# An audio tower on one core: in the second stage, the frequency transform is taken ahead of the query product

## The chip, the cores and the metric

The kernel runs on one core of one Trainium2 chip. The metric is the device time in microseconds (us) of the whole program. A core has five engines that work side by side, each through its own queue in order, and that meet by semaphores: TensorE (PE in the profile; its weight loads are PEld), VectorE (DVE), ScalarE (ACT), GpSimd (POOL) and SyncE (SP), whose queue issues the transfers.

## The reference

Sixty-four items, each 375 tokens of 128 features, pass through five layers, all in float32. The change touches the end of the first layer and the second one. Cut to these:

```python
    Z = _layernorm(Z, g2, b2)          # end of the first layer: 247 tokens left
    return Z @ Wf + bf                 # h

def _L0_attn_ref(x, W, b):             # x is _layernorm(h)
    q = x @ W + b
    q_fft = jnp.fft.rfft(q, axis=1)
    corr_time = jnp.fft.irfft(q_fft * jnp.conj(q_fft), n=T, axis=1)
    corr = corr_time.mean(axis=-1)
    _, delays = jax.lax.top_k(corr, topk)
    ... # q rolled by each of the delays, and the mean of these
    return context + x
h = h + _L0_attn_ref(_layernorm(h), W, b)
```

A layer with experts, a self-attention and a second layer with experts follow; no line of them changes.

## The kernel before

All items stay in on-chip memory between the stages. Each stage is a software pipeline over the 64 items: a function `phase_x(t, r)` on every engine's queue says what the engine does in step t, for items that lag t by a fixed number of steps. `begin` writes the first steps out, `cruise` loops over four steps at a time, `finish` writes the tail, and `meet` interleaves the tail of one stage with the lead of the next. What an engine does in a step stands in the order of its function; nothing reorders it at run time.

Tokens lie in C = 2 chunks of P = 124 rows (247 tokens and one row of padding), and NF = 124 frequencies are kept. TensorE's float32 products show as two MATMUL records each (transposes as one).

The first stage (`phase_a`) is the first layer up to its residual sum; it also carries, in its first steps, one-time work on weights: `linear()`, `recentre()`, `means()` and `modulation()` on VectorE, with partners on TensorE. The second stage (`phase_b`) does this per item, in short names that are used throughout:

- VectorE `measure` and `condense` (L1223, L1231): mean and variance of `h`; GpSimd `root_and_bias` (L464 to L469): the scale and bias of the norm, with a power function at L467.
- ScalarE `normalise` (L958, two instructions): y; TensorE T1 (L712): y transposed; ScalarE L1018: copy with gain g2 and bias b2 applied per feature; TensorE H (L684): times Wf; VectorE L1320: plus bf, from PSUM.
- VectorE measures and condenses that; GpSimd `root` (L456, L458, again a power function); VectorE `normalise` (L1239, two instructions): x.
- TensorE T2 (L720): x transposed; ScalarE L1025: copied out; TensorE Q (L693, 4 records): times Wa; VectorE L1334: plus ba; TensorE F (L703, 8 records): the cosine and sine sums over tokens.
- ScalarE L1030 copies the spectrum into `spectra`, L1033 squares and sums it; GpSimd L505 stores the sum in `power`. VectorE L1310 adds h and x back into `h`.

Between the second and third stage stands a short single computation on all 64 power columns, which picks the delays.

Each buffer of the second stage has two copies and each PSUM bank one user, so most instructions also wait until the reader of the item before (or two before) is done. Such waits are written `wait(engine, semaphore, b)`, and waits for data `engine.wait_ge(semaphore, b + 1)`.

## Time and profile before

| what | value |
|---|---|
| time, median of 3 runs | 1835.27 us (1833.9 to 1835.52) |
| profiled execution: its own time | 1830.92 us |
| profiled execution: its span | 1829.1 us |
| mean granted TensorE clock | 0.975 |
| busy share: PE, PEld, DVE, ACT, POOL | 88, 73, 80, 55, 58% |
| first stage ends, second begins (they overlap) | about 435 to 460 us |
| second stage ends | about 668 us |

The profiled execution is one single run, 4.35 us below the median, of which 1.8 us lie around its span. The page gives shares over the whole program, in which stages with different limits are mixed; the second stage, some 210 us of 1829, has to be read from the timeline. In a timeline a row is one instruction or several like ones merged, with its start, its length and, in brackets, how long the engine had been idle before it and who released it. Records of one engine can overlap by about a tenth of a microsecond, so the distance between two starts, and not the length, is what an instruction takes of its engine.

### The profile page before, as it was taken

Reading aid. Unit: us, or ns where it says so; the run is one execution under the profiler, and the core shown is the slowest. Engines: PE = TensorE matmul, PEld = TensorE weight load, DVE = VectorE, ACT = ScalarE, POOL = GpSimd, SP = SyncE. Lnnn points to the kernel's source line nnn. Section 1 sums busy time; section 2 is a strip of 40 time slices with the busy share of each in tenths; the row PEclk is TensorE's granted clock in tenths of the full one; section 3 lists DMA queues with packets and bytes.
Section 4 is the critical chain, followed back from the end, with each engine's and each line's share of the span. In section 5 each row is a group of like instructions: output and inputs, shape, how many; then the busy total and the mean of one; then the engine's idle time right before and its main releaser. Section 6 shows DMA issues by size and latency. Waiting matters only on the chain.

```text
span 1829.1 us, 42943 instructions
## 1 busy us (share of the span) xinstructions
PE 1613.9 (88%) x10511; PEld 1333.5 (73%) x10511; DVE 1457.5 (80%) x5747; ACT 1012.9 (55%) x2626; POOL 1064.3 (58%) x1937
## 2 busy tenths in 40 slices
PE   5999999998888879999998888882699999999997
PEld 4999999998776665555555477772588888888886
DVE  4999999997888858999999899999666666666652
ACT  1656555555677746677676677771444444444441
POOL 2766677775677736777777766660644444444430
PEclk8999999999999989999999999995899999999999
DMA  3210111110000000000000000000000000000000
GB/s 84 87 29 29 29 30 31 30 31 5 1 0 0 0 1 1 0 0 0 0 0 0 1 1 0 0 0 0 1 13 17 17 14 16 17 14 17 16 15 26
DMA packets 49788, 26.16 MB, mean 14 GB/s; under 512 B 3109, under 2 KB 49225, under 8 KB 49738
## 3 DMA queue, kind: packets, MB, share of 16 engines
q1 hardware_dynamic: 48680, 25.21, 4.8%
q8 instruction: 22, 0.36, 0.1%
q10 hardware_dynamic: 1058, 0.36, 0.1%
q14 instruction: 28, 0.23, 0.0%
HBM read 17.47 MB, written 8.09 MB: 14 GB/s over the span
## 4 chain that ended last, share of the span: by engine, by line
PE 60%; DVE 24%; issue 9%; ACT 5%; DVEq 1%; POOL 1%; DMA 0%; ACTq 0%; POOLq 0%
PE bank L918 6%; PE bank L615 6%; PE bank L647 6%; PE bank L893 6%; PE bank L907 4%; PE bank L760 4%; PE bank L885 4%; PE bank L633 3%; PE bank L637 3%; DVE E_xl L1619 3%; PE bank L929 3%; PE bank L657 3%; ACT narrow L1058 3%; PE bank L767 2%; DVE wide L1223 2%
## 5 line engine op out<-in xcount | busy, mean ns | idle before, releaser
L553 POOL TENSOR_TENSOR narrow<-E_P,gates 124x488 f32<-124x488 f32 x128 | 126.1, 1006 | 178.2 <-PE bank L929 178.2
L1058 ACT ACTIVATE narrow<-bank,narrow 124x128 f32<-124x128 f32 x512 | 146.2, 374 | 110.4 <-PE bank L767 110.4
L1649 DVE TENSOR_SCALAR wide<-bank,cols 128x244 f32<-128x244 f32 x128 | 60.4, 472 | 153.6 <-PE bank L893 153.6
L458 POOL TENSOR_TENSOR narrow<-narrow,mhalf 124x2 f32<-124x2 f32 (+1 forms) x192 | 165.3, 861 | 15.0
L1134 ACT ACTIVATE narrow<-bank,cols 128x244 f32<-128x244 f32 x256 | 104.7, 460 | 116.9 <-PE bank L885 116.9
L760 PE MATMUL bank<-wx,narrow 128*124 128x512 f32 x256 | 127.9, 622 | 26.3 <-DVE wvo L1463 26.3
L456 POOL TENSOR_TENSOR narrow<-narrow,epsilon 124x2 f32<-124x2 f32 (+1 forms) x192 | 63.1, 329 | 150.3 <-DVE narrow L1231 147.7
L647 PEld LDWEIGHTS bank<-wide 128*124 128x124 f32 x1024 | 122.1, 188 | 32.8 <-issue 29.3
L1153 ACT COPY wide<-bank 122x496 f32<-122x496 f32 x128 | 67.2, 575 | 125.4 <-PE bank L929 125.4
L487 POOL TENSOR_TENSOR wide<-wide,narrow 124x512 f32<-124x512 f32 x128 | 130.4, 1040 | 10.2 <-DVE narrow L1281 10.2
L893 PE MATMUL bank<-narrow,w 128*128 128x244 f32 x512 | 129.7, 376 | 2.6 <-DVE wide L1649 2.6
L615 PE MATMUL bank<-wide 128*124 128x128 f32 x1024 | 123.2, 274 | 4.2 <-DVE wx L1217 4.2
L885 PE MATMUL bank<-wide,w 128*128 128x244 f32 x512 | 126.8, 371 | 0.0
L918 PEld LDWEIGHTS bank<-narrow,wide 122*124 122x124 f32 x1024 | 121.5, 187 | 6.2 <-DVE narrow L1630 4.1
L647 PE MATMUL bank<-wide 128*124 128x128 f32 x1024 | 123.2, 274 | 3.0 <-ACT wide L970 3.0
L918 PE MATMUL bank<-narrow,wide 122*124 122x128 f32 x1024 | 122.8, 273 | 3.1 <-DVE narrow L1630 3.1
L615 PEld LDWEIGHTS bank<-wide 128*124 128x124 f32 x1024 | 117.2, 188 | 5.7 <-DVE wx L1217 5.1
L767 PE MATMUL bank<-wx,narrow 128*124 128x512 f32 x256 | 120.7, 594 | 0.0
L521 POOL TENSOR_TENSOR narrow<-narrow 124x512 f32<-124x512 f32 x64 | 81.3, 1270 | 46.7 <-ACT narrow L1058 45.2
L476 POOL TENSOR_TENSOR h<-wide,g1row 124x256 f32 (+1 forms) x64 | 46.8, 732 | 100.0 <-DVE wide L1239 100.0
L1463 DVE SCALAR_TENSOR_TENSOR wvo<-bank,narrow,wvo 124x128 f32<-124x128 f32 x384 | 104.2, 335 | 0.0
L885 PEld LDWEIGHTS bank<-wide,w 128*128 128x128 f32 x512 | 92.9, 191 | 8.7
(226 smaller groups left out, 4707.4 us busy)
## 6 DMA issues: line engine op xcount, KB each, us to landing
wide<-in_x_dram SPq DMA_DIRECT2D x64, 64.0 KB
wide<-in_x_dram SPq DMA_DIRECT2D x64, 62.0 KB
out_dram<-h SPq DMA_DIRECT2D x64, 62.0 KB
wide<-in_x_dram SPq DMA_DIRECT2D x64, 61.5 KB
out_dram<-h SPq DMA_DIRECT2D x64, 61.5 KB
w<-in_L_ffn_W_dram SPq DMA_DIRECT2D x1, 1024.0 KB
wide<-in_L_ffn_beta_w_dram SPq DMA_DIRECT2D x1, 512.0 KB
wx<-in_L_ffn_expert_w_dram SPq DMA_DIRECT2D x1, 512.0 KB
```

What stands on the lines that cost most here:

```text
L458: nc.gpsimd.tensor_tensor(rstd, ve, mhalf[0:ve.shape[0], 0:ve.shape[1]], ALU.pow).then_inc(r_sem, 1)
L487: nc.gpsimd.tensor_tensor(A_A[s][c], A_A[s][c], A_rc[s][:, c, :].unsqueeze(2).broadcast_to([P, H, KV]), ALU.mult).then_inc(a_An, 1)
L553: nc.gpsimd.tensor_tensor(E_PG[0][:, c], E_P[s][:, c, :, :], gate.unsqueeze(2).broadcast_to([P, E, K]), ALU.mult).then_inc(e_PG, 1)
L615: last = mm(bank[5 + c][0:P, i * KV:(i + 1) * KV], A_xT[s][:, KV + c * P:KV + (c + 1) * P], A_G[s][:, i, :], start=True, stop=True)
L647: last = mm(bank[2][0:P, c * D:(c + 1) * D], A_AT[s][:, c, i, :], A_V[(r - 5) % 4][:, i, :], start=(i == 0), stop=(i == H - 1))
L760: mm(bank[3 + 2 * c][0:P, :], C_xT[(r - 4) % 4][:, c * P:(c + 1) * P], wx[:, 0:E // 2, :].rearrange("p e d -> p (e d)"), start=True, stop= ...
L767: mm(bank[4 + 2 * c][0:P, :], C_xT[(r - 4) % 4][:, c * P:(c + 1) * P], wx[:, E // 2:E, :].rearrange("p e d -> p (e d)"), start=True, stop= ...
L885: last = mm(bank[3 + k][:, f * Q4 * K:(f + 1) * Q4 * K], w1[:, e0 + k, f * D:(f + 1) * D], E_xe[qs][:, e0 + k].rearrange("p b k -> p (b k) ...
L893: last = mm(bank[5][:, 0:Q4 * K], w2[:, e0 + k, f, :], E_hm[k][:, f, :], start=(f == 0), stop=(f == FC - 1))
L918: last = mm(bank[7][0:P, c * D:(c + 1) * D], E_PT[(r - 9) % 8][:, c, k, :], E_v[:, k, :], start=(k == 0), stop=(k == NB - 1))
L1058: last = fn(C_t[:, c, e, :], bank[4 + 2 * c][0:P, e * D:(e + 1) * D], ACT.Copy, scale=C_c[s][:, c, E // 2 + e:E // 2 + e + 1])
L1134: fn(E_hm[k][:, f, :], bank[3 + k][:, f * Q4 * K:(f + 1) * Q4 * K], ACT.Gelu, bias=b1col[:, e0 + k, f:f + 1], scale=1.0).then_inc(e_hm, 1)
```

## The change

In the second stage four things are altered.

1. The transform is linear, so F(x Wa + ba) = (F x) Wa + (F 1) ba. The kernel now transforms x itself: x, as it stands, is the stationary operand, and cosines and sines together (248 columns) are the moving one. So the result comes out with features on the partitions, which is what the product with Wa wants. The transpose T2, its copy, and the addition of ba on VectorE go; a copy of the transformed item (`B_fT`, 248 columns, as T2's copy had) takes the copy's place, and ba enters by a product with one row (`dcrow`, which holds T at frequency zero and zeros else). F and Q change places.
2. The gain g2 and bias b2 of the norm are folded into `wf` and `bfrow` once, in the first stage. ScalarE's L1018 becomes a plain copy.
3. The pipeline of the second stage has one step more: each step of the chain from T1 onwards lags by one more, and `finish` writes seven steps in place of six.
4. The order inside a step: TensorE H, T1, F, Q in place of H, Q, F, T1, T2; ScalarE has the copy of yT ahead of `normalise`, and the copies of F and Q behind; VectorE has `normalise` of x ahead of the last `condense`, for an item that was condensed in the step before.

In the first steps of the first stage `linear()` is moved from step 1 to step 0, and the folding adds to TensorE one product and to VectorE five small instructions. Two transfers go to ScalarE's queue under a semaphore of their own (`w_wf`), and the wait for all weights (`w_main`) is taken from the start of the second stage to its step 5 on TensorE.

Cut to what matters:

```diff
@@ pipeline of the second stage on TensorE
-                b = t - 2
+                b = t - 3
                 if is_live(b, N):
                     pe.wait_ge(b_ynT, b + 1)
                     wait(pe, b_h, b)
                     for c in range(C):
                         last = mm(bank[3][0:P, c * D:(c + 1) * D], B_ynT[s][:, c * P:(c + 1) * P], wf[:, :],
                                   start=True, stop=True)
                     last.then_inc(b_H, 1)
-                b = t - 4
-                    pe.wait_ge(b_xT, b + 1)
-                    wait(pe, b_q, b)
-                    for c in range(C):
-                        last = mm(bank[5][0:P, c * D:(c + 1) * D], B_xT[s][:, c * P:(c + 1) * P], wa[:, :],
-                                  start=True, stop=True)
-                    last.then_inc(b_Q, 1)
-                b = t - 5
-                    pe.wait_ge(b_q, b + 1)
-                    wait(pe, b_pw, b)
-                    for k in range(2):
-                        for c in range(C):
-                            last = mm(bank[6][0:NF, k * D:(k + 1) * D], fwd[:, k, c, :], B_q[s][:, c, :],
-                                      start=(c == 0), stop=(c == C - 1))
-                    last.then_inc(b_F, 1)
-                b = t - 1
+                b = t - 2
                     pe.wait_ge(b_yn, b + 1)
                     wait(pe, b_ynT, b)
                     for c in range(C):
                         last = tr(bank[0][:, c * P:(c + 1) * P], B_yn[s][:, c, :], ident[0:P, 0:P])
                     last.then_inc(b_T, 1)
-                b = t - 3
+                b = t - 5
                     pe.wait_ge(b_x, b + 1)
-                    wait(pe, b_xT, b)
-                    for c in range(C):
-                        last = tr(bank[4][:, c * P:(c + 1) * P], B_x[s][:, c, :], ident[0:P, 0:P])
-                    last.then_inc(b_T2, 1)
+                    wait(pe, b_fT, b)
+                    for c in range(C):
+                        last = mm(bank[4][:, 0:2 * NF], B_x[s][:, c, :], fwd[:, :, c, :], start=(c == 0), stop=(c == C - 1))
+                    last.then_inc(b_F, 1)
+                b = t - 6
+                    pe.wait_ge(b_fT, b + 1)
+                    wait(pe, b_pw, b)
+                    mm(bank[5][0:NF, 0:D], B_fT[s][:, 0:NF], wa[:, :], start=True, stop=False)
+                    mm(bank[5][0:NF, 0:D], dcrow[:, :], barow[:, :], start=False, stop=True)
+                    mm(bank[5][0:NF, D:2 * D], B_fT[s][:, NF:2 * NF], wa[:, :], start=True, stop=True).then_inc(b_Q, 1)
@@ ScalarE
-                    fn(B_ynT[s], bank[0][:, 0:TP], ACT.Identity, bias=cols[:, 3:4], scale=cols[:, 2:3])\
-                        .then_inc(b_ynT, 1)
+                    copy(B_ynT[s], bank[0][:, 0:TP]).then_inc(b_ynT, 1)
@@ VectorE, one-time work in the first stage
+            def feed():
+                dve.wait_ge(w_wf, 32)
+                v.tensor_copy(b2wide, cols[:, 3:4].broadcast_to([D, P])).then_inc(p_wf, 1)
+                v.memset(dcrow[:, :], 0.0).then_inc(p_wf, 1)
...
             def modulation():
                 dve.wait_ge(p_mm, 3)
+                v.tensor_scalar(wf[:, :], wf[:, :], cols[:, 2:3], None, ALU.mult).then_inc(p_wf, 1)
+                v.tensor_tensor(bfrow[:, :], bfrow[:, :], bank[6][0:P, 2 * D:3 * D], ALU.add).then_inc(p_wf, 1)
+                dve.wait_ge(p_wf, 2)
+                v.memset(dcrow[:, 0:1], float(T)).then_inc(p_wf, 1)
...
+                if isinstance(t, int) and t == 0:
+                    linear()
                 if isinstance(t, int) and t == 1:
-                    linear()
                     recentre()
                     means()
+                    feed()
@@ VectorE, second stage
-                    v.tensor_tensor(B_q[s], bank[5][0:P, 0:C * D].rearrange("p (c d) -> p c d", c=C),
-                                    barow[:, :].unsqueeze(1).broadcast_to([P, C, D]), ALU.add).then_inc(b_q, 1)
@@ all engines
-            finish(N, U, TAIL, phase_b)
+            finish(N, U, TAIL + 1, phase_b)
```

How this moves instructions is best seen in one step of the loop. TensorE, one full step inside the second stage's loop before (line numbers of the kernel before; `narrow` holds the stage's small buffers, `bank` is PSUM; in brackets the semaphores it waits for):

```order
L684 MATMUL bank<-wf,narrow 124x128 [waits b_h,b_ynT]
L684 MATMUL bank<-wf,narrow 124x128
L693 MATMUL bank<-wa,narrow 124x128 [waits b_q,b_xT]
L693 MATMUL bank<-wa,narrow 124x128
L703 MATMUL bank<-narrow,fwd 124x128 [waits b_pw,b_q]
L703 MATMUL bank<-narrow,fwd 124x128 x3
L709 REGISTER_ALU
L712 MATMUL bank<-ident,narrow 128x124 [waits b_ynT,b_yn]
L712 MATMUL bank<-ident,narrow 128x124
```

and the same place now (line numbers of the changed kernel: L689 is H, L698 T1, L706 F, L713 to L715 Q with the bias row):

```order
L689 MATMUL bank<-wf,narrow 124x128 [waits b_h,b_ynT]
L689 MATMUL bank<-wf,narrow 124x128
L698 MATMUL bank<-ident,narrow 128x124 [waits b_ynT,b_yn]
L698 MATMUL bank<-ident,narrow 128x124
L706 MATMUL bank<-fwd,narrow 128x248 [waits b_fT,b_x]
L706 MATMUL bank<-fwd,narrow 128x248
L713 MATMUL bank<-wa,narrow 124x128 [waits b_pw,b_fT]
L714 MATMUL bank<-barow,dcrow 124x128
L715 MATMUL bank<-wa,narrow 124x128
```

Before, T2 (L720, two more rows) closed the step. Now nothing in a step of TensorE waits for a VectorE result of the same step. VectorE, one step before, from the addition of bf on:

```order
L1320 TENSOR_TENSOR narrow<-bank,bfrow 124x256 [waits b_res,b_H,b_ve]
L36 REGISTER_ALU
L1231 BN_AGGR narrow<-narrow 124x2 [waits b_bn,c_set]
L1231 BN_AGGR narrow<-narrow 124x2
L1223 BN_STATS narrow<-narrow 124x6 [waits b_h,c_set]
L1223 BN_STATS narrow<-narrow 124x6
L27 REGISTER_ALU [waits b_Q]
L1334 TENSOR_TENSOR narrow<-bank,barow 124x256 [waits b_F]
L1231 BN_AGGR narrow<-narrow 124x2 [waits b_bn2,c_set]
L1231 BN_AGGR narrow<-narrow 124x2
L1236 REGISTER_ALU [waits b_res,b_T2]
L1239 TENSOR_SCALAR narrow<-narrow 124x128 [waits b_rstd2]
```

and now (L1323 is the addition of bf, L1234 `condense`, L1226 `measure`, L1242 `normalise`, L1314 the residual sum of the next step):

```order
L1323 TENSOR_TENSOR narrow<-bank,bfrow 124x256 [waits b_res,b_H]
L36 REGISTER_ALU
L1234 BN_AGGR narrow<-narrow 124x2 [waits b_bn,c_set]
L1234 BN_AGGR narrow<-narrow 124x2
L1226 BN_STATS narrow<-narrow 124x6 [waits b_h,c_set]
L1226 BN_STATS narrow<-narrow 124x6
L1239 REGISTER_ALU [waits b_res,b_F]
L1242 TENSOR_SCALAR narrow<-narrow 124x128 [waits b_rstd2]
L1242 TENSOR_SCALAR narrow<-narrow 124x128
L1234 BN_AGGR narrow<-narrow 124x2 [waits b_bn2,c_set]
L1234 BN_AGGR narrow<-narrow 124x2
L1314 ISA [waits b_x]
```

The addition from PSUM with its wait for Q has gone, and `normalise` stands ahead of the last `condense`, so that the residual sum no longer follows directly on the instruction whose result it reads. GpSimd's seven instructions of a step are the same ones in the same order; two of them serve an item that is one step older, and the last one (L505 before) too.

## Rows read from the trace of the kernel before

**Rows 1.** Stretches: length, busy of PE, PEld, DVE, ACT, POOL, granted clock, DMA, GB/s
```profile
300.00:400.00 100.00, 100.00 (x830) 92.78 (x829) 92.31 (x266) 59.01 (x108) 71.18 (x95) 1.00 0.10 31
465.00:645.00 180.00, 155.69 (x1108) 126.14 (x1107) 155.40 (x719) 127.18 (x389) 135.37 (x387) 1.00 0.00 0
```

**Rows 2.** Timeline of the second stage: start us, us, engine, line, out<-in [idle<-releaser]
```profile
553.14 0.47 DVE L1223 BATCH_NORM_STATS2 narrow<-h 124x6 f32 x2
...
553.65 0.42 DVE L1320 TENSOR_TENSOR narrow<-bank,bfrow 124x256 f32<-124x256 f32 x1
...
554.59 0.41 DVE L1334 TENSOR_TENSOR narrow<-bank,barow 124x256 f32<-124x256 f32 x1
...
555.06 0.57 DVE L1239 TENSOR_SCALAR narrow<-narrow 124x128 f32<-124x128 f32 x2
...
555.69 0.43 PE L720 MATMUL bank<-ident,narrow 124*128 124x124 f32 x2
...
555.78 0.43 DVE L1310 TENSOR_TENSOR h<-narrow 124x256 f32 x1
...
556.12 0.48 DVE L1223 BATCH_NORM_STATS2 narrow<-h 124x6 f32 x2
...
556.23 0.37 ACT L1025 COPY narrow<-bank 128x248 f32<-128x248 f32 x1
...
557.12 0.88 ACT L958 ACTIVATE narrow<-h,narrow 124x128 f32 x2
...
558.34 0.37 PE L712 MATMUL bank<-ident,narrow 124*128 124x124 f32 x2
...
558.75 0.56 ACT L1018 ACTIVATE narrow<-bank,cols 128x248 f32<-128x248 f32 x1 [0.75 <-PE bank L712]
...
559.46 0.60 PE L684 MATMUL bank<-wf,narrow 128*124 128x128 f32 x4
...
560.16 0.43 DVE L1320 TENSOR_TENSOR narrow<-bank,bfrow 124x256 f32<-124x256 f32 x1
```

**Rows 3.** Timeline, same columns, POOL's steps, and one VectorE instruction beside them
```profile
551.40 0.20 POOL L464 TENSOR_TENSOR narrow<-nought,narrow 124x2 f32<-124x2 f32 x1 [0.34 <-DVE narrow L1231]
...
552.77 0.44 DVE L1310 TENSOR_TENSOR h<-narrow 124x256 f32 x1
...
552.90 0.38 POOL L456 TENSOR_TENSOR narrow<-narrow,epsilon 124x2 f32<-124x2 f32 x1
...
553.35 0.70 POOL L458 TENSOR_TENSOR narrow<-narrow,mhalf 124x2 f32<-124x2 f32 x1
...
554.56 0.18 POOL L505 COPY power<-narrow 124x1 f32 x1 [0.51 <-ACT narrow L1033]
...
554.75 0.20 POOL L464 TENSOR_TENSOR narrow<-nought,narrow 124x2 f32<-124x2 f32 x1
...
555.17 0.77 POOL L467 TENSOR_TENSOR narrow<-narrow,mhalf 124x2 f32<-124x2 f32 x1
...
556.48 0.70 POOL L458 TENSOR_TENSOR narrow<-narrow,mhalf 124x2 f32<-124x2 f32 x1
```

**Rows 4.** Timeline of TensorE in the fourth stage, same columns
```profile
1121.85 1.05 PE L807 MATMUL bank<-wide 124*124 124x129 f32 x8
1122.74 1.00 PE L817 MATMUL bank<-wide 128*124 128x248 f32 x4
1123.58 0.38 PE L826 MATMUL bank<-ident,wide 124*128 124x124 f32 x2
```

**Rows 5.** Timeline of the start, VectorE, same columns
```profile
14.40 0.86 DVE L1239 TENSOR_SCALAR wide<-wide,narrow 128x128 f32<-128x128 f32 x3 [3.69 <-POOL narrow L458]
...
18.77 0.68 DVE L1187 COPY wide<-bank 128x508 f32<-128x508 f32 x1
```

**Rows 6.** Timeline of TensorE between the first and second stage, same columns
```profile
454.27 0.43 PE L720 MATMUL bank<-ident,narrow 124*128 124x124 f32 x2 [1.67 <-DVE narrow L1239]
456.11 2.69 PE L647 MATMUL bank<-wide 128*124 128x128 f32 x16 [1.41 <-ACT wide L970]
```

117 lines of the change are left out of this document (57 added, 60 removed).

## The prediction

> **What bounds the kernel now.** I read the busy table by stretch first, then the timeline of two steps of the second stage, then GpSimd's part of it. The change acts on the second stage, so the whole-program shares say little. In the stretch by stretch table the reader should see two kinds of stage: from 300 to 400 us TensorE is busy without a gap, while from 465 to 645 us, in the second stage, no engine is: PE 155.7 of 180, DVE 155.4, POOL 135.4, ACT 127.2 [rows 1]. A stage in which two engines stand at 86% and none at 100% is bound by a ring of waits. The ring is in the timeline [rows 2]. VectorE adds bf at 553.65, works through its step and has x at 555.63 (555.06 + 0.57); TensorE transposes x (T2) at 555.69; ScalarE copies it at 556.23 and only behind that, after the spectrum's copy and the square, gets to `normalise` of y, which ends at 558.00 (557.12 + 0.88); T1 follows at 558.34, ScalarE's copy at 558.75, H on TensorE at 559.46, and VectorE adds the next bf but one at 560.16. That is 6.51 us for two steps, 3.255 us a step. Every link waits for the link before it. Full steps are 5 to 63, 59 of them, since F's first item comes in step 5.
>
> **Part 1: the ring is cut.** In the new order T2 does not exist, F reads an x that VectorE finished in the step before, T1 reads a y of the step before, and H reads a copy that ScalarE made in the step before. So the chain from x to the next bf no longer closes within two steps: from x it runs through F, its copy and Q to the square, and comes back only because Q waits for the last square and F for the last copy. I lay the remaining rings out with the lengths of before. Q, spectrum copy, square, next Q: with 0.66 for Q (below), ScalarE's two instructions and the accumulator read 0.89 (from the copy's start at 556.23 to `normalise` at 557.12 is the same three and the copy of T2, so this is an upper value), and 0.1 a hand-over, about 1.8 us. T1, copy, `normalise`, next T1: 0.37 + 0.56 + 0.88 + 0.2 = 2.0 us. bf, x, then F and Q in the next step, H in the one after: about 2.0 from bf to x [rows 2], 0.84 + 0.66 + 0.60 on TensorE, 0.2 between, 4.3 us over two steps, 2.15 a step. None of these reaches the length of an engine's own step, so next I sum each engine by itself.
>
> **Part 2: each engine's own step.** VectorE: its unstalled step runs from `measure` at 553.14 to the next at 556.12, 2.98 us [rows 2]. The addition of ba (0.41) goes. Between the end of x (555.63) and the residual sum that reads it (555.78) it paused 0.15; `condense` now lies between, so the pause goes too. 2.42 us, at most 2.57. ScalarE: from the copy at 556.23 over the spectrum, the square and `normalise` to 558.00 is 1.77, with a copy of 0.37 among them that the copy of the transformed item replaces; the copy of yT, 0.56 with gain and bias, becomes a plain one of 0.37 too [rows 2]. Some 2.15 us. TensorE: in the fourth stage eight records of 129 columns take 0.89 (1121.85 to 1122.74), 0.11 each, and four of 248 columns 0.84 (1122.74 to 1123.58) [rows 4]. H is 4 of the first kind, 0.44; T1 at most 0.37; F becomes 4 of the second, 0.84; Q becomes 6 of the first, 0.66, the row with ba among them. 2.3 us. Before it was 0.44 + 0.44 + 0.89 and two pairs of transposes, about 2.5, so TensorE's own work hardly shrinks. What is removed there is worth little; what counts is where the waits stand. A bound for the product with one row, which this trace has nowhere in a loop: at nothing below, at a full product (0.22) above, which I take; it is under cover either way.
>
> GpSimd: its seven instructions stay as they are, and this makes it the next one. From L464 to the end of the second power function, no wait for another engine among them, 554.75 to 557.18 (556.48 + 0.70) is 2.43 us, and 551.40 to 554.05 is 2.65 [rows 3]; eight neighbouring steps lie between these two ends, the mean near 2.5. The store of the power adds 0.19 (554.56 to 554.75). So 2.62 to 2.84 a step, and I take 2.70. VectorE waits for GpSimd at `normalise` (b_rstd2), so all engines fall in with this. The wait that this order adds behind GpSimd is none: a store that waits for the square, with `root_and_bias` of the next item queued behind it, is there before as well (0.51 idle [rows 3]). Now the square comes earlier against GpSimd's own position, because TensorE starts its step unhindered; by the lengths above H, T1, F, Q, copy and square end 2.3 + 1.0 us after the step's start, and GpSimd gets to the store about 3.9 us after VectorE's start of the step (residual sum 0.34, `measure` 0.51, bf 0.42 and `condense` some 0.2, then 2.45 for its six). So 0.6 us of cover; if that is gone, the store's wait is back.
>
> Why the two ends of GpSimd differ: L456 takes 0.38 where VectorE's residual sum (552.77 to 553.21) lies over it, and 0.19 to 0.20 elsewhere; the power function beside `normalise` of x (555.06 to 555.63) takes 0.77 and not 0.70 [rows 2, 3]. These delays are small, and a shorter step makes them no rarer; the upper end 2.84 covers them.
> The Trainium skill, SBUF — State Buffer, § Who interferes with whom, says that VectorE and GpSimd share one pair of ports, that `tensor_scalar` in its two-port mode takes it as an exclusive lock for the whole instruction, and that a VectorE instruction with two SBUF inputs contends with GpSimd's reads. By that rule taken to its end, GpSimd would stand still under the residual sum and `normalise`, and this is the slow rival below; the row beside `normalise` (0.77 against 0.70) does not bear out a full block here.
>
> Steady part: 59 x (3.255 - 2.70) = 32.7 us. Ends: 59 x (3.255 - 2.62) = 37.5 and 59 x (3.255 - 2.84) = 24.5.
>
> **Part 3: where the stages meet.** T2 of the first items held ScalarE up: it was released by x at 454.27 after 1.67 us of idle, its copy stood ahead of the last copies of the first stage, and TensorE then idled 1.41 before L647, which ran at 2.69 where TensorE's sixteen records of 0.11 need 1.8 [rows 4, 6]. Without T2 in the way the last first-stage product starts some 1.4 us earlier and keeps its rate (0.9). I take 2.3, bounds 0 and 3.5. The step more at the tail: in exchange the last item's chain loses T2 and the addition of ba (0.43 + 0.41 [rows 2]), and the tail's steps have less in them than full ones. I take nothing, bounds a gain of 0.8 and a loss of one step, 2.7.
>
> **Part 4: the start.** `linear()` began at 18.77; now it follows directly on the first `normalise`, which ends at 15.26 (14.40 + 0.86) [rows 5], 3.5 us earlier. What is between moves behind it, so only part is gained, and the folding adds a product (0.22 at the rate above) and three VectorE instructions (at most 0.42 each, as the addition of bf) on the way to the first scores. From there on TensorE is without a gap [rows 1], so what is won stays. I take 1.7, bounds a loss of 1.5 (the addition alone) and a gain of 3.5. The transfers that moved queues are waited for only where weights of the same age already were; the later wait for all weights falls some 400 us after their issue and costs nothing.
>
> **Sum.** 32.7 + 2.3 + 0 + 1.7 = 36.7 us. Against the profiled execution's own time, 1830.9 - 36.7 = 1794.2. That execution is 4.35 below the median of the runs, 1835.27, against which the result will be put: 1835.3 - 36.7 = 1798.6 us.
>
> **Rivals.** A: GpSimd is not delayed as much, or its first instructions overlap closer; the step falls to 2.42 to 2.60, VectorE's own. At 2.5, 59 x 0.755 = 44.5, and with 4 for the rest 1787 us (down to 1782). For it: 2.43 without the store has been seen. Against: with the store it has never been below 2.6 in rows. Chance 0.15.
> B: the store keeps a wait for the square, 0.3 of the 0.51 it has now, with `root_and_bias` queued behind it; the step stands at 3.0 (2.85 to 3.15). 59 x 0.255 = 15, with 4: 1816 us (1807 to 1825). For it: that wait ends later than the ring in every step now. Against: 0.6 us of cover. Chance 0.20.
> C, slower: VectorE's residual sum and `normalise` block GpSimd for their whole length, 0.43 + 0.57 a step, since GpSimd would then always be at work and has no idle time to lie in: 2.43 + 0.19 + 1.0 = 3.62 us. 59 x 0.365 = 21.5 more, less 4: 1853 us. It decides once GpSimd's step passes 3.32 (3.255 plus 4/59). For it: L456's 0.38. Against: 0.77 for the power function. Chance 0.05. This is also what the skill's rule on the shared ports gives, if the block were full.
> D: the ring isn't cut but only moved, a wait across a step holds at 3.2 to 3.3: 1831 to 1838, no change or little. Chance 0.04.
>
> **How the numbers follow.** The forecast, a GpSimd-bound step of 2.62 to 2.84, has 0.56: 1794 to 1807 with the middle of the rest. A has 0.15, B 0.20, C 0.05, D 0.04. A range of 1786 to 1815 us holds the forecast with the bounds of start and meeting, two thirds of A and half of B, about 0.8. A difference of 0.2%, 3.7 us, is what a measurement of this kernel can tell from no change. Faster by more: forecast, A, B and a little of D, 0.91. Within: 0.03. Slower: C and some of D, 0.06.
>
> **What the changed profile would show.** The stretch of the second stage should be about 32 us shorter. POOL should have the highest busy share of it, near 95%, with hardly any idle before the store, and VectorE should idle at `normalise`, released by the power function. ScalarE's idle before the copy of yT should shrink. TensorE's share falls or stands at about 85%. If the store still idles half a microsecond, B is right. If VectorE has no gap, A. If L456 and the power functions are stretched to 0.6 and 1.2, C. If the time between the steps of the ring alternates as now, D. The prediction is wrong in its size if a GpSimd instruction costs other than before, and in its sign only if the step passes 3.32.

## The result and the profile after

The changed kernel takes **1783.97 us** (median, 1783.85 to 1786.65), the kernel before 1835.34 in the same comparison: ratio 0.973, 95% interval 0.9718 to 0.9742, so 51.4 us less. Forecast were 36.7 us less, 1798.6 us, with a range from 1786: the result lies just below its low end. The profiled execution of the changed kernel has a span of 1784.8 us and a time of its own of 1786.65 us, 2.7 above the median, where that of before was 4.4 below it. These two distances go with the mean granted clock: the profiled execution of before had 0.975 and that of the changed kernel 0.971. At like clocks the difference is 47 to 49 us: at 0.975 the kernel before takes 1830.9 and the changed one 1783.85; at 0.971 the kernel before, run again beside the experiments, takes 1834.9 to 1836.0, and the changed one 1786.65.

Lines of the changed kernel in the second stage: TensorE H L689, T1 L698, F L706, Q L713 to L715 with the product of one row at L714; ScalarE copy of yT L1008, `normalise` L953, copy of F L1019, spectrum L1024, square L1027; VectorE residual sum L1314, `measure` L1226, bf L1323, `condense` L1234, `normalise` L1242; GpSimd L468 to L473, L460, L462 and the store L509.

The busy table of two stretches (length, then busy PE, PEld, DVE, ACT, POOL, granted clock, DMA, GB/s):

```profile
465.00:645.00 180.00, 172.60 (x1036) 147.17 (x1036) 156.94 (x771) 129.23 (x443) 136.13 (x427) 0.94 0.00 0
480.00:600.00 120.00, 120.00 (x759) 104.70 (x759) 117.58 (x570) 95.93 (x331) 105.86 (x333) 1.00 0.00 0
```

In the first stage, from 300 to 400, TensorE is busy for all of 100 us as before [rows 1]. The stretch that before lay inside the second stage now reaches over its end, which came at 622.68 (the product of all power columns) and no longer at 668.11; so the stretch to read is 480 to 600. There TensorE is busy for all of its 120 us, VectorE for 117.6, GpSimd for 105.9. What is left of waits in that stretch (engine, line, releaser, sum in us, times, longest):

```profile
ACT wide L1024 <- PE bank L715: 23.6, 47, 0.5
POOL narrow L468 <- issue: 3.0, 12, 0.3
DVE narrow L1242 <- POOL narrow L462: 0.7, 4, 0.2
```

ScalarE waits half a microsecond a step for TensorE's Q; the other two lines are together less than 0.1 a step. Forecast was the reverse: GpSimd at 95%, VectorE waiting for its power function, TensorE at 85%. The timeline of a step shows why (columns as in [rows 2]):

```profile
541.96 0.38 PE L698 MATMUL bank<-ident,narrow 124*128 124x124 f32 x2
...
542.17 1.01 PE L706 MATMUL bank<-fwd,narrow 124*128 124x248 f32 x4
...
542.35 0.20 ACT L1027 ACTIVATION_READ_ACCUMULATOR narrow<-bank 124x1 f32 x1
...
543.01 0.38 PE L713 MATMUL bank<-wa,narrow 128*124 128x128 f32 x2
543.06 0.18 POOL L509 COPY power<-narrow 124x1 f32 x1
...
543.26 0.63 DVE L1242 TENSOR_SCALAR narrow<-narrow 124x128 f32<-124x128 f32 x2
543.33 0.29 PEld L714 LDWEIGHTS bank<-barow,dcrow 1*124 1x124 f32 x2
543.33 0.48 PE L714 MATMUL bank<-barow,dcrow 1*124 1x128 f32 x2
543.35 0.19 POOL L469 TENSOR_TENSOR narrow<-narrow,epsilon 124x2 f32<-124x2 f32 x1
...
543.62 0.70 POOL L471 TENSOR_TENSOR narrow<-narrow,mhalf 124x2 f32<-124x2 f32 x1
543.73 0.29 PEld L715 LDWEIGHTS bank<-wa,narrow 128*124 128x124 f32 x2
543.73 0.48 PE L715 MATMUL bank<-wa,narrow 128*124 128x128 f32 x2
543.95 0.52 PEld L689 LDWEIGHTS bank<-wf,narrow 128*124 128x124 f32 x4
544.05 0.60 PE L689 MATMUL bank<-wf,narrow 128*124 128x128 f32 x4
...
544.71 1.00 PE L706 MATMUL bank<-fwd,narrow 124*128 124x248 f32 x4
...
545.48 0.18 POOL L509 COPY power<-narrow 124x1 f32 x1
```

From F (542.17) to F (544.71) the step is 2.54 us; over the whole stage it is 2.533. By starts, T1 takes 0.21, F 0.84, the first product of Q 0.32 (543.01 to 543.33), the product of one row 0.40 (to 543.73), the second product of Q 0.32 (to 544.05), H the remaining 0.44 or so. Q is 1.04 us, not the 0.66 of the forecast. At L714 and L715 the weight load starts together with its product, while at L689 it starts 0.10 ahead. The grouped lines of 480 to 600 say the same for all steps (count, busy us, mean ns, idle before):

```profile
L715 PE MATMUL bank<-wa,narrow 128*124 128x128 f32 x96 | 23.2, 323 | 0.0
L714 PE MATMUL bank<-barow,dcrow 1*124 1x128 f32 x96 | 22.9, 318 | 0.0
...
L715 PEld LDWEIGHTS bank<-wa,narrow 128*124 128x124 f32 x96 | 14.0, 185 | 5.8
L714 PEld LDWEIGHTS bank<-barow,dcrow 1*124 1x124 f32 x96 | 13.7, 179 | 5.9
```

GpSimd goes from store to store in 2.42 us (543.06 to 545.48), the store included, which [rows 3] had at 2.62 to 2.84. It runs three steps at this rate (2.42 to 2.44) and takes 2.83 to 2.85 for the fourth, in which it pauses. It is ahead of TensorE then: where TensorE's step is shorter (below), the pause is gone.

**Where the time went**, by marks in the two profiled executions (the first stage's last transpose, H of step 5 and of step 64 of the second stage, the product of all power columns, the end):

| part | before | after | difference | forecast |
|---|---|---|---|---|
| up to the end of the first stage's transposes | 430.75 | 428.30 | -2.45 | -1.7 |
| from there to step 5 of the second stage | 31.38 | 29.95 | -1.4 | -2.3 |
| its 59 full steps | 191.78 | 149.14 | -42.6 | -32.7 |
| its tail | 14.20 | 15.29 | +1.1 | 0 |
| all that follows | 1161.0 | 1162.1 | +1.1 | 0 |
| span | 1829.1 | 1784.8 | -44.3 | -36.7 |

The medians differ by 51.4 and these two executions by 44.3: the other 7.1 is where each of them lies beside its median, 4.4 below and 2.7 above, at the clocks given above.

### The profile page after: what moved, and what is told of

The parts are those of the page before. It is cut to its first block, busy times and chain, and to the rows that moved or that the text cites. A ratio compares the mean times of both kernels' runs of the same rounds, so it can differ in the third digit from the quotient of the medians.

```text
span 1784.8 us, 42322 instructions
## 1 busy us (share of the span) xinstructions
PE 1600.8 (90%) x10257; PEld 1331.5 (75%) x10257; DVE 1438.4 (81%) x5688; ACT 996.5 (56%) x2626; POOL 1051.6 (59%) x1937
## 4 chain that ended last, share of the span: by engine, by line
PE 66%; DVE 22%; issue 6%; ACT 3%; DVEq 1%; POOL 1%; DMA 0%; ACTq 0%; POOLq 0%
PE bank L621 6%; PE bank L653 6%; PE bank L912 6%; PE bank L887 6%; PE bank L754 4%; PE bank L901 4%; PE bank L879 4%; PE bank L639 3%; PE bank L643 3%; PE bank L663 3%; DVE E_xl L1615 3%; PE bank L923 3%; PE bank L706 3%; PE bank L761 3%; ACT narrow L1052 2%
## 5 line engine op out<-in xcount | busy, mean ns | idle before, releaser
L462 POOL TENSOR_TENSOR narrow<-narrow,mhalf 124x2 f32<-124x2 f32 (+1 forms) x192 | 163.7, 853 | 15.0
L653 PEld LDWEIGHTS bank<-wide 128*124 128x124 f32 x1024 | 122.9, 189 | 34.1 <-issue 29.3
L460 POOL TENSOR_TENSOR narrow<-narrow,epsilon 124x2 f32<-124x2 f32 (+1 forms) x192 | 58.6, 305 | 151.2 <-DVE narrow L1234 148.4
L653 PE MATMUL bank<-wide 128*124 128x128 f32 x1024 | 124.0, 275 | 4.3 <-ACT wide L965 4.3
L973 ACT ACTIVATE wide<-bank,ident,cols 128x376 f32<-128x376 f32 x64 | 42.6, 665 | 103.9 <-PE bank L631 103.9
```

Source lines behind the costliest of these rows:

```text
L462: nc.gpsimd.tensor_tensor(rstd, ve, mhalf[0:ve.shape[0], 0:ve.shape[1]], ALU.pow).then_inc(r_sem, 1)
L653: last = mm(bank[2][0:P, c * D:(c + 1) * D], A_AT[s][:, c, i, :], A_V[(r - 5) % 4][:, i, :], start=(i == 0), stop=(i == H - 1))
```

## The experiments

Step means from here on the mean distance between H of neighbouring full steps in the profiled execution. Where a comparison had several rounds, the interval is that of the ratio to the kernel before.

**What bounds the step: TensorE or GpSimd?** Three kernels take away the product of one row, GpSimd's store, and both.

```diff
-                    mm(bank[5][0:NF, 0:D], B_fT[s][:, 0:NF], wa[:, :], start=True, stop=False)
-                    mm(bank[5][0:NF, 0:D], dcrow[:, :], barow[:, :], start=False, stop=True)
+                    mm(bank[5][0:NF, 0:D], B_fT[s][:, 0:NF], wa[:, :], start=True, stop=True)
```

> The changed kernel without the product of one row that brings in the bias ba (so ba is left out of the result). In the changed kernel's second stage TensorE has no gap and a step takes 2.533 us; GpSimd takes 2.43 in three steps of four and about 2.84 in the fourth, where its loop turns, which also makes 2.53. Theory 1, TensorE alone is the bound: TensorE's step loses the 0.41 us between the starts of this product and the next and falls to about 2.1, the stage's step falls to the next engine's, VectorE's or GpSimd's, 2.43 to 2.5; 59 steps give 2 to 6 us, 1778 to 1782. Theory 2, GpSimd is the bound, alone or together with TensorE: the step stays at 2.53 and the time at 1784, while TensorE shows a gap of 0.4 us a step.

Measured: 1775.68 us, ratio 0.9661 to 0.9693, step 2.428. Its timeline, TensorE:

```profile
540.62 1.10 PE L706 MATMUL bank<-fwd,narrow 124*128 124x248 f32 x4 [0.16 <-DVE narrow L1241]
...
541.56 0.38 PE L713 MATMUL bank<-wa,narrow 128*124 128x128 f32 x2
...
541.78 0.38 PE L714 MATMUL bank<-wa,narrow 128*124 128x128 f32 x2
...
542.00 0.61 PE L689 MATMUL bank<-wf,narrow 128*124 128x128 f32 x4
```

The two products now take 0.22 each, so the third had cost 1.04 - 0.44 = 0.60 us of TensorE, and TensorE has time to wait for x before F. The step shrinks by 0.105 only, to that of GpSimd, which now has no pause (2.41 to 2.44 from store to store). The step is that of the first theory; the time lies 2 us below its range.

```diff
-                    wait_apart(pool, b_pw, b + 1, c_set)
-                    nc.gpsimd.tensor_copy(power[:, b:b + 1] ..., B_pw[s]).then_inc(b_P, 1)
@@ ScalarE
-                    fn(B_junk, bank[5][0:NF, 0:2 * D], ACT.Square, accum_out=B_pw[s]).then_inc(b_pw, 1)
+                    fn(B_junk, bank[5][0:NF, 0:2 * D], ACT.Square,
+                       accum_out=power[:, b:b + 1] ...).then_inc(b_pw, 1)
```

> The changed kernel with the same result, but ScalarE's square writes its sum straight into the power column, and GpSimd's store of it (L509, 0.14 to 0.19 us) is gone. Theory 1, TensorE alone is the bound: nothing changes, 2.53 a step and 1784 us. Theory 2, GpSimd alone is: the step falls by 0.14 to 0.19, 59 steps give 8 to 11 us, 1773 to 1776. Theory 3, the two are of equal length: the step stays at 2.53, 1784, and only both cuts together bring something. What I said in the prediction, that GpSimd bounds at 2.62 to 2.84, is theory 2 with another number.

Measured: 1780.6 us, 0.9687 to 0.9727, step 2.533, the same as with the store. GpSimd isn't the bound of the changed kernel. The 3.4 us that are won don't lie in the steps of the second stage; they lie in the fifth, below.

> Both cuts: no product for ba (ba is left out of the result) and no store on GpSimd. Theory 1: as without the product alone, down to VectorE's step of 2.42 to 2.5, 1778 to 1782 us. Theory 2: as without the store alone, 1773 to 1776, unless TensorE stood next. Theory 3: the step falls to VectorE's, 2.40 to 2.45, 59 x 0.1 = 6 us, about 1778, while each cut alone brought nothing.

Measured: 1769.29 us, 0.9631 to 0.9663, step 2.405. VectorE from residual sum to residual sum, with no idle in between:

```profile
539.76 0.43 DVE L1307 TENSOR_TENSOR h<-narrow 124x256 f32 x1
...
542.15 0.42 DVE L1307 TENSOR_TENSOR h<-narrow 124x256 f32 x1
```

So three engines stand close together: TensorE 2.53, GpSimd 2.43, VectorE 2.405.

**Why the one row costs 0.60.** A full product stands in its place, on the same bank and accumulating in the same way.

```diff
-                    mm(bank[5][0:NF, 0:D], dcrow[:, :], barow[:, :], start=False, stop=True)
+                    mm(bank[5][0:NF, 0:D], B_fT[s][:, 0:NF], wa[:, :], start=False, stop=True)
```

> The changed kernel with the product of one row replaced by a full one of 128 rows into the same place (it adds the item's own product a second time, so the result is another one). In the changed kernel the three products of Q take 0.31, 0.41 and 0.32 us, without the one-row product the two others take 0.22 each, so the one-row product costs 0.60. Theory A, what costs is the change of the number of rows from 128 to 1 and back: with 128 rows each product takes 0.22, the step of TensorE falls to 2.15, and the stage to GpSimd's 2.43: 1778. Theory B, what costs is a third product that accumulates onto the first in the same bank: 2.53 stays, 1784.

Measured: 1774.82 us (one execution), step 2.429; the three products start at 542.60, 542.82, 543.04, and H at 543.26, 0.22 each. A third product that accumulates is cheap; one whose operands have one row isn't. The same with the full result: `dcrow` with 124 rows, zero but for its first element, and `barow` with ba in each.

```diff
-        barow = sb("barow", [1, D])
-        dcrow = sb("dcrow", [1, NF])
+        barow = sb("barow", [P, D])
+        dcrow = sb("dcrow", [P, NF])
...
-            act.dma_start(barow[:, :], ba.unsqueeze(0)).then_inc(w_main, 16)
+            act.dma_start(barow[:, :], rows(ba, P)).then_inc(w_main, 16)
```

> The changed kernel with the product of one row made a product of 124 rows: dcrow has 124 rows, all zero but its first element, and barow has ba in all of them; the result is the full one. My theory, from the run in which a product of 128 rows stood in its place: the one row costs TensorE 0.60 us because the number of rows changes twice, 124 rows cost 0.22; TensorE's step falls to 2.15 and GpSimd's own, 2.43, is the bound. 59 x 0.10 = 6 us less than the changed kernel, and 2 to 4 of the scatter behind the second stage: 1773 to 1779 us. Rival: it is not the count of rows but this product's operands (a table that is mostly zeros, a constant pair), or 124 rows between two products of 128 cost like one row: step 2.53, 1783 us.

Measured: 1776.09 us, 0.9669 to 0.9696, step 2.428. Its timeline, TensorE and its loads:

```profile
542.33 0.38 PE L713 MATMUL bank<-wa,narrow 128*124 128x128 f32 x2
542.44 0.29 PEld L714 LDWEIGHTS bank<-barow,dcrow 124*124 124x124 f32 x2
...
542.55 0.38 PE L714 MATMUL bank<-barow,dcrow 124*124 124x128 f32 x2
542.66 0.29 PEld L715 LDWEIGHTS bank<-wa,narrow 128*124 128x124 f32 x2
...
542.77 0.38 PE L715 MATMUL bank<-wa,narrow 128*124 128x128 f32 x2
542.88 0.51 PEld L689 LDWEIGHTS bank<-wf,narrow 128*124 128x124 f32 x4
542.99 0.60 PE L689 MATMUL bank<-wf,narrow 128*124 128x128 f32 x4
```

With 123 more rows of work the product takes 0.22 in place of 0.40, and its neighbours 0.22 in place of 0.32: each load again starts 0.11 ahead of its product. The change between 124 and 128 rows, which the kernel has anyway between F and Q, costs nothing of the kind, and the stationary operand is still mostly zeros; it is the one row. By medians 7.9 us are won by two array sizes, one transfer and one memset; 59 x 0.105 = 6.2 of them are the step's.

**ba out of the second stage.** ba only adds a constant to each item's transform at frequency zero, so the third stage can add it back: a 125th row of both operands of its inverse product holds ba and the frequency's table.

```diff
+            + [(inv[NF:NF + 1, k, c * P:(c + 1) * P], tab[0:1, :])
+               for k, tab in enumerate((tab_fwd_cos, tab_fwd_sin)) for c in range(C)],
...
+            + [(C_G[s][NF:NF + 1, k, :], ba.unsqueeze(0)) for s in range(2) for k in range(2)]}
...
-                    fn(C_G[s], spectra[:, t], ACT.Copy, scale=factor).then_inc(c_G, 1)
+                    fn(C_G[s][0:NF], spectra[:, t], ACT.Copy, scale=factor).then_inc(c_G, 1)
```

First together with the removed store:

> A version with the full result that should beat the changed kernel: ba is left out of the second stage (at frequency zero it adds only a constant to the correlation) and comes in with the inverse transform of the third stage, as a 125th row of both operands, one table row of ones beside ba, so that no instruction is added there; and ScalarE writes the power column itself. Theory 1 (TensorE was the only bound at 2.533, VectorE stands next at 2.41): 59 x 0.125 = 7.4 us in the second stage and about 1 in its tail, 1775 us. Rival: the 125th row or the shorter queue of the third stage costs something there, up to all of it: 1784.

Measured: **1770.36 us**, 0.9639 to 0.9666, step 2.406, the fastest of all with the full result, 13.6 us below the changed kernel. And with the store:

> ba is left out of the second stage and enters in the third, by a 125th row of both operands of the inverse product there; the result is the full one. GpSimd keeps its store of the power. The step should be GpSimd's own, 2.43 us, the one that the kernel without the product of one row showed; against the version that also has no store (2.406, 1770.4 us) that is 1.5 us more, and 1 to 5 us for what comes after the second stage: 1772 to 1776 us. Rival: one more reader and writer of the power column cost nothing here: 1770 us, no difference. If the step is 2.5 or more, my reading of GpSimd's step is wrong.

Measured: 1777.44 us, 0.9676 to 0.9711, step 2.434, some 1.4 above what was expected. GpSimd's timeline:

```profile
542.22 0.18 POOL L511 COPY power<-narrow 124x1 f32 x1
...
544.66 0.18 POOL L511 COPY power<-narrow 124x1 f32 x1
```

2.44 a step, no idle: this is GpSimd's own step, and the kernel without the bias is bound by it. Between these two kernels lie 7.1 us, of which 59 x 0.028 = 1.7 are the step; of the 13.6 us above, 7.5 (59 x 0.127) are the step's.

The rest lies further on. Counted from the product of all power columns to the end, the three kernels without the store take 1156.0, 1157.1 and 1156.8 us, all that have it 1160.0 to 1163.2. By marks the difference is in the fifth stage, where nothing was edited: from its first to its last product with the gates (L901 in the changed kernel) it takes 490.9 to 493.4 us in the eleven kernels with the store, against 487.1, 488.5 and 486.6 in the three. Its first 24 items scatter, 173.0 to 175.6 us over both groups; the next 32 take 260.0 to 260.3 in the eleven and 256.8 or 256.9 in the three. There VectorE computes `E_xl` from two operands in SBUF while GpSimd multiplies by the gates, two instructions of 1.0 us each (merged here). The changed kernel:

```profile
1520.77 1.96 POOL L557 TENSOR_TENSOR narrow<-E_P,gates 124x488 f32<-124x488 f32 x2 [3.06 <-PE bank L923]
...
1521.80 1.22 DVE L1615 TENSOR_TENSOR E_xl<-narrow,E_xh 124x256 fp32r<-124x256 f32 x1
```

and the kernel without the store, in one item of eight:

```profile
1494.68 2.21 POOL L551 TENSOR_TENSOR narrow<-E_P,gates 124x488 f32<-124x488 f32 x2 [3.15 <-PE bank L917]
...
1495.62 0.41 DVE L1609 TENSOR_TENSOR E_xl<-narrow,E_xh 124x256 fp32r<-124x256 f32 x1
```

VectorE's instruction starts 1.03 us after the first gate product in one and 0.94 in the other, so behind or ahead of the start of the second product. Behind it, it takes 1.22 and ends 0.3 after GpSimd's pair; ahead of it, 0.41, and GpSimd's pair takes 0.25 more. TensorE waits for `E_xl` (0.62 us in the changed kernel's item), and the item with 0.41 is done in 7.34 us where its neighbours take about 8.13: 0.79 in one item of eight, 3.2 in 32 items, which is the difference. Among these 32 items each of the three kernels has four with 0.41 or 0.42, and none of the eleven has one below 1.08. Why one edit in the second stage moves this start by 0.1 us some 600 us later was not tried. It is also part of why these three kernels came out below what was expected of them (1784, about 1778 and 1775 us).

**What the parts are worth alone.** The new arithmetic with the depth of before, T1 back behind Q and the yT copy behind `normalise`:

```diff
@@ TensorE (H, F, Q and all others one step less behind; T1 last)
-                b = t - 3
+                b = t - 2
...
-                b = t - 2
-                    pe.wait_ge(b_yn, b + 1)
...
+                b = t - 1
+                    pe.wait_ge(b_yn, b + 1)
```

> The changed kernel's arithmetic with the pipeline of before: T1 and the copy of yT in the same step as the norm of y, TensorE in the order H, F, Q, T1, six steps of tail. Theory A, the step more is what cuts the ring: now ScalarE's norm, T1, its copy, and behind it in ScalarE's queue the copies of F and Q and the square close a ring within a step, 0.88 + 0.1 + 0.37 + 0.1 + 0.37 + 0.3 + 0.26 + 0.6 = 3.0 us; 59 x 0.47 = 27 us over the changed kernel, about 1811. Theory B, the new arithmetic alone does it, since T2 and the addition of ba are gone from the ring: the step stays at 2.53 and the time at 1784.

Measured: 1829.17 us (one execution), step 3.268: nothing is left of the gain in the steps. Neither theory had this, and the mechanism isn't the one that was expected. Its timeline:

```profile
551.69 0.38 PE L714 MATMUL bank<-ident,narrow 124*128 124x124 f32 x2
...
552.10 0.37 ACT L1013 COPY narrow<-bank 128x248 f32<-128x248 f32 x1 [1.21 <-PE bank L714]
...
552.52 0.70 PE L689 MATMUL bank<-wf,narrow 128*124 128x128 f32 x4 [0.46 <-ACT narrow L1013]
```

T1 (L714 there) ends TensorE's step, the copy follows, and H at the head of the next step waits for the copy: TensorE's own 2.53 plus this round trip, 552.52 - 551.69 = 0.83 in place of T1's 0.21, give 3.15 of the 3.27.

The depth and ScalarE's order, but the arithmetic and TensorE's order of before (H, Q, F, T1, T2). VectorE also keeps its order of before, with `normalise` of x last and the residual sum directly behind it, in this run and in the next; what the next expectation calls VectorE's new order is only its items, one step older:

```diff
@@ TensorE, T1 stays behind Q and F
-                b = t - 1
+                b = t - 2
                     pe.wait_ge(b_yn, b + 1)
@@ ScalarE, the copy of yT goes to the head
+                b = t - 2
+                    act.wait_ge(b_T, b + 1)
...
```

> The kernel before with its old arithmetic (T2, ba on VectorE, gain and bias on ScalarE) and only the step more: yT copied ahead of the norm of y on ScalarE, T1 for the item normalised in the step before, everything behind it one step later, seven steps of tail. The changed kernel with the old depth has shown a step of 3.27 us, so the new arithmetic alone brings nearly nothing. Theory A, depth and arithmetic both count, and in this order the next bound is VectorE's own step with its addition of ba, 2.98 us: 59 x 0.27 = 16 us less than before, about 1815 to 1819. Theory B, depth alone does all of it: step 2.55, 1790 or so. Theory C, the old ring is still closed through T2: no change, 3.25.

Measured: 1865.01 us (one execution), step 3.743: 30 us slower than before, which none of the theories had.

```profile
544.39 0.37 PE L712 MATMUL bank<-ident,narrow 124*128 124x124 f32 x2
...
544.80 0.56 ACT L1013 ACTIVATE narrow<-bank,cols 128x248 f32<-128x248 f32 x1 [1.51 <-PE bank L712]
...
546.03 0.35 ACT L1025 COPY narrow<-bank 128x248 f32<-128x248 f32 x1
...
546.43 0.70 PE L693 MATMUL bank<-wa,narrow 128*124 128x128 f32 x4 [0.32 <-ACT narrow L1025]
```

ScalarE's copy of yT, now at the head of its queue, waits 1.51 for T1 (L712), which TensorE has behind Q and F; `normalise` and the copy of T2 are queued behind it on ScalarE; Q waits for that copy, F and T1 stand behind Q: 544.39 to the next T1 at 548.13 is 3.74. The test of this is T1 directly behind H, everything else the same:

```diff
@@ TensorE
                     last.then_inc(b_H, 1)
+                b = t - 2
+                if is_live(b, N):
+                    ... (T1)
                 b = t - 5
                     pe.wait_ge(b_xT, b + 1)
```

> The arithmetic of before with one step more and the new order on ScalarE and VectorE, as in the run whose step came out at 3.743 us; now TensorE's T1 also stands directly behind H, as in the changed kernel. My theory: there the copy of yT at the head of ScalarE's queue waited 1.5 us for a T1 that stood behind Q and F on TensorE, and that alone closed a ring in the step. With T1 early this wait goes, and the step is set by an engine's own work, VectorE's 2.4 with the addition of ba (0.41), or ScalarE's with its copy of 0.56: 2.8 to 3.0 us, time 1812 to 1823 us. Rival: the depth helps only with the new arithmetic, since x, T2, its copy, Q, the addition and F remain one chain: the step stays at 3.2 or more, and the time at 1832 us or above.

Measured: 1821.45 us (one execution), step 3.085. The time is in the range that was expected, the step 0.09 above it. So the position of T1 alone was worth 0.66 a step, and depth and the orders of TensorE and ScalarE with the old arithmetic bring 59 x 0.169 = 10 us in the steps. What holds it at 3.085:

```profile
543.61 0.43 PE L720 MATMUL bank<-ident,narrow 124*128 124x124 f32 x2 [0.26 <-DVE narrow L1239]
...
544.15 0.69 PE L684 MATMUL bank<-wf,narrow 128*124 128x128 f32 x4
...
544.88 0.43 DVE L1320 TENSOR_TENSOR narrow<-bank,bfrow 124x256 f32<-124x256 f32 x1 [0.32 <-PE bank L684]
```

T2 waits for VectorE's x, H stands behind T2, and VectorE's bf, on the way to the next x, waits for H. T2, which only the new arithmetic removes, closes a ring with VectorE once more. The other 42.6 - 10 = 33 us of the steady part come once the arithmetic is new as well, and with it VectorE's order; these two were not tried apart.

**The folding.** Gain and bias back on ScalarE's copy, nothing folded:

```diff
-                    copy(B_ynT[s], bank[0][:, 0:TP]).then_inc(b_ynT, 1)
+                    fn(B_ynT[s], bank[0][:, 0:TP], ACT.Identity, bias=cols[:, 3:4], scale=cols[:, 2:3])\
+                        .then_inc(b_ynT, 1)
```

> The changed kernel, but gain and bias of the norm stay where they were, on ScalarE's copy of yT (0.56 in place of 0.37), and nothing is folded into wf and bfrow. If TensorE's own step of 2.533 is the bound and ScalarE (16 of 20 us busy) has 0.5 us a step to spare, the step stays at 2.533 us, and the folding's one product and three instructions at the start give back at most 1 us: 1782 to 1785 us. Rival: the longer copy on the way from T1 to H, or in front of the copy that Q needs, shows in the step: 2.6 us or more, 1788 us and above.

Measured: 1783.55 us, 0.9717 to 0.9752, step 2.533. The 0.19 us that the folding takes from ScalarE lie in its idle half microsecond. In this kernel the folding is worth nothing in the step.

**The start.** `linear()` back in step 1:

```diff
                 if isinstance(t, int) and t == 0:
-                    linear()
...
                 if isinstance(t, int) and t == 1:
+                    linear()
```

> The changed kernel with linear() back in VectorE's step 1. In the changed kernel the last item of the first stage came 2.45 us earlier than before, 0.5 of which the first transfer had landed earlier. My theory: linear() gives 3.5 us and the folding costs up to 1.5, so moving it back costs 2 to 3.5 us, all of it ahead of the first scores: 1786 to 1787.5. Rival: the start hangs on the landing of the router's weights (TensorE waited 1.27 us for them in the changed kernel), and linear() moves nothing: 1784.

Measured: 1790.43 us, 0.975 to 0.978, 6.5 above the changed kernel by medians. By marks the first scores come at 39.33 in place of 36.65 and the last transpose of the first stage at 430.49 in place of 428.30: 2.2 us are `linear()`, or 2.0 counted from each run's own first product (7.80 and 7.58). The profiled spans of the two differ by just these 2.2. The four executions without the move have a mean granted clock of 0.969 to 0.972, those of the changed kernel 0.971 to 0.975; at like clocks, 0.972 and 0.971, they take 1788.84 and 1789.39 against 1786.65. So the 1790.43, above the 1786 to 1787.5 that was expected, holds 2.2 to 2.7 us of the move; the rest goes with the lower clock of its executions.

## Why the prediction was wrong

**Part 1, the ring is cut: right.** The rings laid out there (1.8, 2.0, 2.15 a step) are all below the shortest step measured, 2.405. Each instruction that stood in the ring of [rows 2] now finds its data ready; only ScalarE waits, and it has the time.

**Part 2 is where it failed, in two terms.** The first is TensorE's own step. It was put at 2.3 from rows of the fourth stage [rows 4], none of which has a product of one row, and that product was bounded by a full one, 0.22, "under cover either way". H and F came as forecast (0.44, 0.84) and T1 at 0.21 in place of at most 0.37. Q came at 1.04 in place of 0.66, since the one row costs 0.60 with what it does to its neighbours. The bound from above was no bound: fewer rows are not less time. Its cover was also misjudged, since TensorE was 0.4 from being the bound, not outside it. The Trainium skill, TensorE: Matmul & The Clock Gate, § Step-by-step: what each phase is for, says that a weight load is pulled ahead of a running product when the row groups don't conflict or it goes to the background buffer, and that its time goes by columns, not rows. The loads' own durations agree (179 ns for one row, 185 for 128); what differs here is that the loads around the one row are not ahead, whose reason no run here shows.

**The second is GpSimd's step**, 2.70 in place of 2.43 with its store. Both ends of the estimate came from stretches in [rows 3] in which GpSimd's instructions were stretched or not back to back, and the store was added in full (0.19) although starts show 0.14 for it (543.06 to the next instruction at 543.20); the other six take 2.28. The mean of its two power functions in 480 to 600 fell as well, from 751 and 726 ns before to 708 and 697. That delays "a shorter step makes no rarer" was wrong in this kernel: L456 took 0.37 or 0.38 in 16 of 37 steps before, its successor L460 never more than 0.20. The residual sum now falls into the power function L471 (0.70 or 0.71), and not onto the start of L460. What is left are 0.28 to 0.30 for L469 in one step of four, and VectorE's `normalise` takes 0.59 to 0.66, where before it had 0.57 or 0.58.

TensorE's step was put too short and GpSimd's too long, so the wrong engine was named: GpSimd was said to set 2.70, while TensorE sets 2.533. 59 x (3.255 - 2.533) = 42.6, and that is what was measured, ten more than the forecast.

**Part 3.** The meeting brought 1.4 of 2.3. TensorE and ScalarE in the changed kernel:

```profile
451.17 0.37 ACT L1008 COPY narrow<-bank 128x248 f32<-128x248 f32 x1 [5.26 <-PE bank L698]
...
452.21 1.03 ACT L965 COPY wide<-bank 128x496 f32<-128x496 f32 x2
...
453.29 3.04 PE L653 MATMUL bank<-wide 128*124 128x128 f32 x16 [2.16 <-ACT wide L965]
```

The last product of the first stage starts 2.8 us earlier than in [rows 6], but 2.45 of these come from the start; where 1.4 was forecast, 0.4 came. T2 no longer holds ScalarE up, but in the new order the copy of yT stands ahead of the last copies of the first stage, and waits 5.26 for T1 (L698); TensorE idles 2.16 before L653 in place of 1.41. The product then takes 3.04 in place of 2.69. The busy table of that stretch, of the changed kernel:

```profile
445.00:460.00 15.00, 11.22 (x62) 10.22 (x62) 6.02 (x33) 4.69 (x12) 6.74 (x18) 0.77 0.01 2
```

and of the one before:

```profile
445.00:460.00 15.00, 10.06 (x74) 9.18 (x73) 7.53 (x31) 7.01 (x15) 6.15 (x14) 0.91 0.01 2
```

The granted clock is 0.77 there, before it was 0.91, so part of what the meeting won went back in this way. The tail cost 1.1, inside its bounds.

**Part 4.** `linear()` begins at 15.02 directly behind the first `normalise`, 3.75 us earlier than in [rows 5], as forecast:

```profile
15.02 0.68 DVE L1181 COPY wide<-bank 128x508 f32<-128x508 f32 x1
```

What arrives at the end of the first stage is 2.45, of which 0.5 stands before anything that was changed (the first product starts at 7.58, before at 8.11); the remaining 1.9, and the 2.0 to 2.2 that the run without the move lost, lie a little above the 1.7 that was taken. That run, with the folding and without the move, reaches the end of the first stage as long after its first product (422.69) as the kernel before (422.64): the folding, put at up to 1.5, cost nothing there.

**The rivals.** A named VectorE's own step, 2.42 to 2.60, as what is left if GpSimd is faster. The step lies in its range, and the time (1787) is the nearest of all, but VectorE sets it only once both TensorE's and GpSimd's extra work is gone (2.405). It had 0.15, and the bound that did set the step was no rival at all. B did not come: the store's wait is gone, ScalarE ends the square at about 542.55 and GpSimd gets to the store at 543.06, 0.5 of cover where 0.6 was worked out. C did not come: the full block that the Trainium skill, SBUF — State Buffer, § Who interferes with whom, gives for a two-port instruction of VectorE would hold GpSimd up for its half of `normalise`; L469 at 543.35 lies in the middle of `normalise` (543.26 to 543.89) and takes 0.19, L471 at 543.62 over its last quarter microsecond and takes 0.70. These GpSimd operands have two elements a partition; beside one of 488, in the fifth stage, VectorE does wait for the whole of it (1.22 in place of 0.41). Rings of D's kind do exist, but only in the kernels in which a part of the change is missing (3.268, 3.743, 3.085).

**Sum.** 36.7 was forecast as the difference of two profiled executions, and 44.3 it is: +9.9 for the steps, +0.75 for the start, -0.9 for the meeting, -1.1 each for the tail and what follows. Put against the median of before, this gives 1791; the measured 1784 is 7 lower by where the two profiled executions lie beside their medians. The range reached 12.6 below the forecast. The parts moved the result by 7.6 and this by 7.1 us, so neither alone would have left the range. The 7.6 are the prediction's own error, the 7.1 chance in which executions were profiled.

## What to carry to other kernels

When a ring of waits is cut, the step falls to the longest engine, so every engine's own step must be added up with the care that was spent on the ring; an operation that the trace doesn't show must not be taken as covered on an engine within half a microsecond of being the bound. A product of one row for a bias is not small: pad it to the rows of its neighbours, or add the bias where it is needed once. Depth, order and arithmetic of a pipeline are tried together or not at all: without the depth and the order that goes with it nothing was won in the steps; without the arithmetic and VectorE's order 10 us were; with the depth and ScalarE's order alone 30 us were lost.

## What was not expected of the hardware

- A float32 product of one row between products of 128 rows costs TensorE 0.60 us, 124 rows in its place 0.22. The loads of it and of its successor start with their products and not 0.11 ahead.
- With GpSimd and VectorE both nearly always at work, the delay moved from GpSimd's power functions (means of 751 and 726 ns to 708 and 697) and L456 (272 to 196) in part to VectorE's `normalise` (0.57 to as much as 0.66).
- A VectorE `tensor_tensor` with both inputs in SBUF took 1.22 us beside a GpSimd product of 124x488 that had started before it, and 0.41 when it started first. One item of eight on the other side of this race made 32 items of the fifth stage 3.2 us shorter in the three kernels without GpSimd's store; what moves the start by 0.1 us is open.
